# Not storing 59 of 256 transposed chunks of A, and transposing them again in later passes

### Which function is being tuned?

```python
# layer 0
A_prime = a * A + (1 - a) * I
x0 = relu((A_prime @ x) / A_prime.sum(axis=1)[:, None] @ W.T + b)
x = layernorm(x + x0)
# layer 1, with lap_mul(A, x) = d * (A @ (d * x)), d = 1 / sqrt(A.sum(axis=-1))
z = leaky_relu(lap_mul(A, x) @ W1 + b1)
d2 = max(sq[:, None] + sq[None, :] - 2 * z @ z.T, 0)      # sq = sum(z * z)
S = exp(-sqrt(d2 + 1e-10) / 2), only the 4 largest of each row kept
x = layernorm(x + lap_mul(S + A, x) @ W2 + b2)
```

### What was edited?

`is_stored` is false for 59 chunks, chosen by row block: 10 in row block 0, 9 in row block 1, down to 1 in row block 10, spread over the columns left and right of the diagonal. For these, pass 0 makes no copy to `a_t` and no store. Where a later pass comes to one (30 chunks in pass 1, 59 in pass 2), the chunk is loaded from `adj` as it lies there and transposed on TensorE, by the code that already does it in pass 0 (`natural`).

```diff
-STORED = "all"
...
+    NAT = [10, 9, 8, 7, 6, 5, 4, 4, 3, 2, 1, 0, 0, 0, 0, 0]
+
+    def spread(cols, n):
+        return [cols[(2 * m + 1) * len(cols) // (2 * n)] for m in range(n)]
+
+    unstored = [spread(list(range(b)), min(b, NAT[b])) + spread(list(range(b, NB)), NAT[b] - min(b, NAT[b]))
+                for b in range(NB)]
+
     def is_stored(b, c):
-        return STORED == "all" or (STORED == "upper" and c >= b)
+        return c not in unstored[b]
...
-    at_dram = nc.dram_tensor("at_scratch", (NB * NB, P, TI, IB), f32, kind="Internal").ap() if STORED != "none" else None
+    at_dram = nc.dram_tensor("at_scratch", (NB * NB, P, TI, IB), f32, kind="Internal").ap()
...
-            if STORED != "none":
-                for s in range(ATS):
-                    act.wait_ge(at_out[s], 16 * ((sts[G0] - s + ATS - 1) // ATS))
+            for s in range(ATS):
+                act.wait_ge(at_out[s], 16 * ((sts[G0] - s + ATS - 1) // ATS))
```

### What does the profiler show before the change?

How to read it: one execution, slowest core, us unless ns; L and a number is a source line. 1 busy time by engine, 2 the same in 40 slices (tenths; PEclk the granted TensorE clock), 3 DMA queues, 4 the chain that set the end, 5 groups by cost and what they waited for, 6 DMA issues and landing times.

```text
span 4202.2 us, 48537 instructions
## 1 busy us (share of the span) xinstructions
PE 3790.0 (90%) x18114; PEld 3029.1 (72%) x18114; DVE 3295.1 (78%) x2851; ACT 2435.0 (58%) x2802; POOL 1166.1 (28%) x1056
## 2 busy tenths in 40 slices
PE   6788888899999999999999888988888599999998
PEld 5666777777888888867777677777777466766766
DVE  5666666666665665688888999999999888888887
ACT  5656665555555555567765444444454366666665
POOL 3333333333333333200001111111111243333442
PEclk8999999999999999999999999999999899999999
DMA  9999999999999999989980000000000299999997
GB/s 306 325 324 325 326 325 321 319 325 311 318 320 320 311 308 303 306 323 340 340 320 7 8 8 8 8 8 8 8 8 8 85 339 353 356 351 345 354 351 283
DMA packets 335754, 1009.84 MB, mean 240 GB/s; under 512 B 26624, under 2 KB 76672, under 8 KB 285344
## 3 DMA queue, kind: packets, MB, share of 16 engines
q1 hardware_dynamic: 327328, 989.95, 69.1%
q0 software_dynamic: 8192, 16.79, 1.1%
HBM read 721.62 MB, written 285.02 MB: 240 GB/s over the span
## 4 chain that ended last, share of the span: by engine, by line
DVE 34%; PE 30%; DMA 22%; issue 7%; ACT 6%; POOL 1%; SPq 1%; ACTq 0%; DVEq 0%; POOLq 0%
DVE rparts L779 13%; DMA at_scratch<-a_t 11%; DMA a_nat<-at_scratch 11%; DVE rparts L781 9%; DVE a_lo L592 9%; PE t_ps L820 7%; PE acc L834 5%; PE acc L836 5%; PE acc L835 5%; ACT a_hi L449 4%; PE x_ps L844 2%; PE x_ps L842 2%; PE x_ps L843 2%; ACT a_t L455 1%; POOL fold L365 1%
## 5 line engine op out<-in xcount | busy, mean ns | idle before, releaser
L834 PE MATMUL acc<-a_hi,v_hi 128*128 128x512 f32 x2592 | 1114.9, 430 | 98.3 <-DVE a_lo L592 65.2
L592 DVE TENSOR_TENSOR a_lo<-t_ps,a_hi 128x1024 fp32r<-128x1024 f32 x512 | 626.3, 1224 | 676.0 <-ACT a_hi L449 674.5
L592 DVE TENSOR_TENSOR a_lo<-a_nat,a_hi 128x1024 fp32r<-128x1024 f32 x784 | 949.0, 1221 | 182.4 <-ACT a_hi L449 175.9
L449 ACT ACTIVATE a_hi<-a_nat 128x1024 fp32r<-128x1024 f32 x784 | 817.9, 1058 | 424.2 <-DMA a_nat<-at_scratch 258.8
L836 PE MATMUL acc<-a_lo,v_hi 128*128 128x512 f32 x2592 | 1031.9, 398 | 0.0
L835 PE MATMUL acc<-a_hi,v_lo 128*128 128x512 f32 x2592 | 1028.7, 397 | 0.0
L455 ACT ACTIVATE a_t<-t_ps 128x1024 f32<-128x1024 f32 x512 | 526.2, 1028 | 706.3 <-DMA at_scratch<-a_t 493.9
L365 POOL TENSOR_TENSOR fold<-a_nat 128x1024 f32<-128x1024 f32 x256 | 616.8, 2409 | 1096.6 <-DVE rparts L598 1083.6
L548 ACT ACTIVATE sc<-t_ps 128x1024 f32<-128x1024 f32 x512 | 519.4, 1027 | 563.6 <-PE t_ps L934 368.0
L834 PEld LDWEIGHTS acc<-a_hi,v_hi 128*128 128x128 f32 x2592 | 496.3, 191 | 322.2 <-DVE a_lo L592 142.4
L820 PE MATMUL t_ps<-consts,a_nat 128*128 128x128 f32 x4096 | 552.9, 280 | 172.5 <-DVE a_lo L592 100.8
(11 more groups left out here) (84 smaller groups left out, 3073.0 us busy)
## 6 DMA issues: line engine op xcount, KB each, us to landing
a_nat<-at_scratch SPq DMA_DIRECT2D x392, 1024.0 KB, 5.3
a_nat<-in_adj_dram SPq DMA_DIRECT2D x256, 1024.0 KB, 8.6
at_scratch<-a_t SPq DMA_DIRECT2D x512, 512.0 KB, 8.2
term<-in_x_dram SPq DMA_DIRECT2D x16, 256.0 KB, 9.1
x_scratch<-y SPq DMA_DIRECT2D x16, 256.0 KB, 9.8
term<-x_scratch SPq DMA_DIRECT2D x64, 64.0 KB, 1.8
v_scratch<-term SPq DMA_DIRECT2D x64, 64.0 KB, 1.5
sc<-x_scratch SPq DMA_DIRECT2D x16, 256.0 KB, 5.5
```

The costliest lines, as they stand in the source:

```text
L449: nc.scalar.activation(a_hi[g % SPLITS][:, :, :], src, ACT.Copy).then_inc(hi_done, 1)
L592: nc.vector.tensor_tensor(a_lo[g % SPLITS][:, :, :], src, a_hi[g % SPLITS][:, :, :], ALU.subtract).then_inc(lo_done, 1)
L834: nc.tensor.matmul(into[:, :], hi[:, j, :], a, start=start, stop=False)
```

### How long did it take before?

| what | us |
|---|---|
| median of 3 runs | 4194.52 |
| the profiled execution | 4204.03 |
| its span in the profile | 4202.2 |
| TensorE (PE) busy | 3790.0 (90%) |
| VectorE (DVE) busy | 3295.1 (78%) |
| ScalarE (ACT) busy | 2435.0 (58%) |
| GpSimd (POOL) busy | 1166.1 (28%) |

### Did it help?

The kernel needs nearly the same time, 0.35% less.

| | before | after |
|---|---|---|
| median of 7 runs, us | 4193.87 (4192.41 to 4203.01) | 4181.77 (4171.48 to 4187.98) |
| ratio | | 0.9965, 95% interval 0.995 to 0.998 |
| profiled execution, us | 4204.03 | 4187.98 |
| its span, us | 4202.2 | 4186.2 |
| TensorE busy, us | 3790.0 | 3882.6 |

What follows compares the result with a forecast made beforehand. Pass 0 was taken as bound by DMA, and soon by TensorE once 59 stores go. 4194.5 - 150 (pass 0) + 110 (40 in pass 1, 70 in pass 2) = about 4155 us, range 4105 to 4205.

Steps and rivals of the forecast that it cites:

- Pass 0 is bound by DMA, and freed of stores it meets TensorE's limit; 150 us: Pass 0: removing 59 stores takes away 192 us of DMA; with loads and TensorE both tight, 150 us are gained.
- Pass 1 loses 40 us: Pass 1: 30 chunks are transposed at about 2.1 us of TensorE each, partly hidden by slack; 40 us lost with waits.
- Pass 2 loses 70 us: Pass 2: 59 chunks are transposed at about 2.1 us of TensorE each; at least 62 us lost, 70 with waits.
- their bytes stay: Pass 1 and 2: loads of the unstored chunks move as many bytes as before; only transposes were counted as added.
- Pass 2 was bound by DMA before, at 3.0 us a chunk: Pass 2: DMA at about 350 GB/s sets 3.0 us a chunk, TensorE needs 2.56 us; this slack hides part of the transposes.
- A transpose at 0.13 us and a matmul at 0.213 us: TensorE: estimated times of a transpose and a 512-wide matmul, from the mix of late chunks; a singly multiplied chunk about 4.7 us.
- Adding up row blocks as if their slack were one sum: Pass 2: TensorE work totalled per row block, as 16 x 2.56 + 10 x 2.1, 62 us against 47 in row block 0.
- The way to a slower kernel, 4290 us: Pass 0 paced by load buffers and GpSimd's fold returns only about 90 us; TensorE hides no transposes; chance of slower 0.11.

### Why the prediction had the direction and missed the size

The forecast was 4155 us, 40 us faster; the kernel took 4181.77 us, 12 us faster. (Pass 0 multiplies A and stores it transposed; pass 1 reads 136 of its 256 chunks back, pass 2 all of them, in 16 row blocks of 16.) **The main cause of the measured outcome: leaving out 59 stores shortens pass 0 by 140 us, and the later passes give back 125 of them, 32 in pass 1 and 93 in pass 2.** With stored chunks read in place of the 59 in the later passes, and nothing transposed there, the kernel took 4058.61 us (run once), and passes 1 and 2 had their old lengths, 440 and 853 us; so the gain and the loss are each what the traces' split says.

- *Pass 0 is bound by DMA, and freed of stores it meets TensorE's limit; 150 us.* Right that the stores were the limit, 10 us too much: 140. DMA was busy 0.99 to 1.00 and ScalarE waited for stores; afterwards TensorE was 91 to 97% busy between 100 and 1200 us. Row block 1, forecast not to end in less than 78 us, took 79.6; row block 5, forecast at 88, took 98.0 where 105.2 were before. TensorE and DMA are there both almost full; that they overlap imperfectly is the likely reason for the rest, and no run shows it. Nor does one show whether the stores cost by their bandwidth or by the way round the three buffers that they leave from: in pass 0 DMA moved at most 325 GB/s over 100 us, stores and loads together, and in pass 2 it reached 377, nearly all loads.

- *Pass 1 loses 40 us.* Right, 8 us too much: 32. With the same chunks loaded from where stored chunks lie, but transposed, pass 1 took 471 us against 473, and with the chunks read from `adj` but not transposed 438, so the transposes are all of it.

- *Pass 2 loses 70 us: this is the step that failed; it lost 93.* Two kernels split it. With the transposes but no reading of adj pass 2 took 924 us, 72 more than before. With the reading of adj but no transposes it took 873 us, 21 more. Together 93. The forecast had priced the transposes alone, at 70, and met the 72 by luck, as each of its terms was off: it took 47 us for a row block of pass 2 that had taken about 52, though the trace from which it was written shows about 62 halves in 100 us, which is 3.2 us a chunk and not 3.0; it took 41 us of TensorE for a row block's matmuls, where about 46 are measured, and 2.1 us for a transposed chunk's transposes, where 1.75 are. It had said of the loads that "their bytes stay" and left them at nothing. The bytes did stay, but in pass 2 a load from adj landed 6.7 us after its issue, one from the scratch tensor 5.4 us, and with three buffers every delay is passed on. At 1.3 us later over three loads in flight, 0.43 us for each of 59 chunks would be 26 us (an estimate made after the fact); 21 were measured.

- *Pass 2 was bound by DMA before, at 3.0 us a chunk.* Wrong, though it read 0.94 busy and 350 GB/s. With five load buffers in pass 2 in place of three the kernel before took 4135.7 us, a ratio of 0.984 (0.982 to 0.986): pass 2 fell from 852 to 792 us, and its DMA moved 377 GB/s where it had moved 349. ScalarE's waits for loads in pass 2 fell from 198 to 1 us. A chunk of pass 2 had taken 52.3 / 16 = 3.27 us, and what set this was the way round a buffer: VectorE frees it, SyncE issues the load, 5.3 us later it lands. The Trainium skill, DMA: Bandwidth & Descriptors, section "Anatomy of one DMA — SWDGE (gpsimd) path", fits one DMA as 2.0 us plus its bytes at 436 GB/s, an estimate of 4.4 us for 1.05 MB; the shortest landing here, of a load issued from SyncE, was 4.6 us, so by that estimate much of it is there even for one load without company.

- *A transpose at 0.13 us and a matmul at 0.213 us.* Each was off, and the errors cancelled in the sum for an unstored chunk (4.5 us measured at full pace, 4.7 forecast). Matmuls start 0.23 us apart, and the transposes add 1.75 us to a chunk, not 2.1. The slack that was to hide them was 52.3 - 46 = 6.3 us in a row block, and a row block with n unstored chunks adds 1.75n. Summed over the row blocks, TensorE's work alone makes pass 2 about 42 us longer (an estimate); with the transposes alone it was 72. Of 59 x 1.75 = 103 us of transposes, 31 were hidden, where 61 could have been. Part of the rest is TensorE standing still in its order until the chunk to be transposed next has landed: 17 us in the kernel with the transposes and no reading of `adj`. The kernel before had no such wait in pass 2, as ScalarE met a late load there, ahead of TensorE.

- *Adding up row blocks as if their slack were one sum.* Partly wrong, and little hangs on it. In row blocks 3, 4 and 5 three to five unstored chunks stand side by side. With only the order of pass 2 changed, so that they are spread among stored ones, the kernel took 4170.76 us, a ratio of 0.993 (0.991 to 0.995) where the changed kernel has 0.9965 (0.995 to 0.998). Pass 2 took 925 us in place of 945: 13 us less in the row blocks whose order changed, 7 of them in row block 3 (67.2 to 60.1 us, where TensorE's work is about 58), and 6 us less in the five row blocks that were the same. Some of this may be the granted clock, which read 0.99 there against 0.98. The gain by the order and the 21 us of the loads aren't two parts of a sum: in row block 3 loading from the scratch tensor, with the order as it was, gave the same 7 us.

- *The way to a slower kernel, 4290 us.* It didn't come. Its first half, that the three buffers and not the stores pace pass 0, is refuted by the 140 us. Its second half, that TensorE would wait for loads, was real in pass 2 but small: 29 us, in the waits of the changed kernel from 3226 us on:

```profile
PE t_ps L827 <- DMA a_nat<-in_adj_dram: 29.4, 19, 8.7
```

The changed kernel with five buffers took 4124.16 us, a ratio of 0.982 (0.980 to 0.984) to the kernel before with three, and the unchanged one with five 0.984 (0.982 to 0.986). The change is worth about as little with five buffers as with three: its cost in pass 2 is then 873 - 792 = 81 us. There the unchanged pass waits 1 us for loads though the DMA share reads 0.99, its row blocks take 48 us at best, and TensorE needs about 46 of them. Only 2 us are left to hide transposes in.

What stays open: why loads from adj land later than scratch loads in pass 2 and not in pass 1. Both read 2 KB pieces in place of 8 KB ones. Pass 2 has, unlike pass 1, GpSimd's gathers of small rows on the same engines; that these make the difference wasn't tried. Nor was a spread order together with five buffers, nor more buffers for the stores of pass 0.

### What carries over to other kernels?

When work is moved from a stage bound by one resource to a stage that seems to be bound by the same one, first ask what really bounds the second: a DMA share of 0.94 with few loads in flight can be the way round the buffers, and one kernel with two more buffers tells. Even a share of 0.99 stood beside 1 us of waits for loads here, so look at who waits for a load before you call a stage bound by DMA. Price a moved load by its landing time, not by its bytes alone, when every landing is waited for. And take an engine's pace from the distance between starts in a full stretch of the timeline, not from a mean duration or from a division of two unknowns.

### What did the runs show of the hardware that was not expected?

- In the kernel that reads the 59 chunks from `adj` and transposes none, the same 1.05 MB load, 128 partitions, took a median of 5.5 us to land from rows of 2 KB and 5.6 us from 8 KB pieces in pass 1, but 6.7 and 5.4 us in pass 2.
- More loads in flight land later each and still bring more: with five buffers in the kernel before the median landing rose from 5.3 us to 6.7 to 6.9 us, by buffer, and the rate from 349 to 377 GB/s.
- Two transposes of 128 x 128 f32 on TensorE start about 0.11 us apart (in the changed kernel, the median) while each is recorded with 276 ns. The Trainium skill, TensorE: Matmul & The Clock Gate, section "Part 4: PE-mode transpose", gives about 275 ns for one of bf16 in a kernel's context; the duration agrees, but at full pace it is the 0.11 us that a kernel pays.
- Where pass 0 no longer waited for stores, TensorE's granted clock rose from 0.94 to 1.00 (100 to 300 us), though much of that stretch was transposes (TensorE busy 161 and 192 of 200 us). That is, between its levels of 1.2 and 2.4 GHz, nearly always the upper one. The kernel before and the changed one, windows of all engines:

```profile
100.00:300.00 200.00, 160.90 (x903) 133.66 (x904) 124.86 (x146) 120.82 (x134) 77.40 (x36) 0.94 1.00 324
```

```profile
100.00:300.00 200.00, 192.49 (x1169) 162.99 (x1168) 161.22 (x184) 117.72 (x128) 97.41 (x46) 1.00 0.96 306
```
